# GELU by one ScalarE function instead of square, argument, tangent and product

### What is the reference?

```python
def _L0_ffn_ref(x, ...):
    Wg = dequant_nvfp4(gate_W_packed, gate_scales)      # 4096 x 512
    Wu = dequant_nvfp4(up_W_packed, up_scales)
    Wd = dequant_nvfp4(down_W_packed, down_scales)      # 512 x 4096
    gate = jnp.einsum('th,nh->tn', xt, Wg)
    up = jnp.einsum('th,nh->tn', xt, Wu)
    gelu = jnp.tanh(0.7978845608028654 * (gate + 0.044715 * gate ** 3)) * gate * 0.5 + gate * 0.5
    inter = gelu * up
    out = jnp.einsum('tn,hn->th', inter, Wd)

x = x + _L0_xattn_ref(_layernorm(x), ctx_1024, ...)     # cross attention, 16 heads
x = x + _L0_ffn_ref(_layernorm(x), ...)
```

### What does the change do?

The constants of the tanh form go. `square`, `argument`, `tangent` and `gelu` become one ScalarE activation, `Gelu_apprx_tanh`, of the gate block, put where `square` stood, except the first, which now stands behind the four exponentials of the last attention unit. It signals `gelu` itself. All of VectorE's `argument` and `gelu` calls go, and the factor in `gated` loses its half and one scaling. In the last attention unit VectorE's `transposed_attn(u)` now comes ahead of `gated(0)`.

```diff
-            def square(n):
+            def gelu(n):
...
-                e.activation(gact[n % 3][:, :], gate_source(n), ACT.Square, scale=1.0 / CODE).then_inc(S["g2"], 1)
-
-            def tangent(n):
-                e.wait_ge(S["arg"], n + 1)
-                e.activation(gact[n % 3][:, :], gact[n % 3][:, :], ACT.Tanh, scale=GELU_A * GELU_C / CODE).then_inc(S["tanh"], 1)
+                e.activation(gact[n % 3][:, :], gate_source(n), ACT.Gelu_apprx_tanh, scale=1.0 / CODE).then_inc(S["gelu"], 1)
...
             u = UNITS - 1
-            square(0)
             for h in range(QH):
                 exponential(u, h)
-            tangent(0)
-            square(1)
+            gelu(0)
             transposed_attn(u)
-            tangent(1)
+            gelu(1)
...
-            def argument(n):
-                e.wait_ge(S["g2"], n + 1)
-                e.scalar_tensor_tensor(out=gact[n % 3][:, :], in0=gact[n % 3][:, :], scalar=1.0 / GELU_A, in1=gate_source(n), op0=ALU.add,
-                                       op1=ALU.mult).then_inc(S["arg"], 1)
-
-            def gelu(n):
-                e.wait_ge(S["tanh"], n + 1)
-                e.scalar_tensor_tensor(out=gact[n % 3][:, :], in0=gact[n % 3][:, :], scalar=1.0, in1=gate_source(n), op0=ALU.add,
-                                       op1=ALU.mult).then_inc(S["gelu"], 1)
-
             def gated(n):
...
-                e.scalar_tensor_tensor(out=gact[n % 3][:, :], in0=gact[n % 3][:, :], scalar=0.5 / CODE ** 2, in1=up_source(n),
+                e.scalar_tensor_tensor(out=gact[n % 3][:, :], in0=gact[n % 3][:, :], scalar=1.0 / CODE, in1=up_source(n),
                                        op0=ALU.mult, op1=ALU.mult).then_inc(S["inter"], 1)
...
-            argument(0)
             inverse(u, 0, 1)
...
-            gelu(0)
-            argument(1)
+            transposed_attn(u)
             gated(0)
-            transposed_attn(u)
-            gelu(1)
             gated(1)
...
             for p in range(PAIRS):
...
-                square(n + 2)
-                tangent(n + 2)
+                gelu(n + 2)
...
-                square(n + 3)
+                gelu(n + 3)
```

More of the change, by code:

```diff
@@ L58 @@
 STRIP = P // QH
-GELU_C = 0.7978845608028654
-GELU_A = 0.044715
 CODE = 2.0 ** -14
@@ L76 @@
 d_c0 d_c1 d_c2 dec scaled wh wl
-gate up g2 arg tanh gelu inter ih il down yadd
+gate up gelu inter ih il down yadd
 gprod uprod gev uev gadd uadd sums bh bl dh dl d_r d_rm rebuilt tokens tokens1 th tl
@@ L1113, in scalar_program @@
             inter_hi(1)
-            square(2)
+            gelu(2)
             for h in range(QH):
                 value_hi(NQ - 1, h, LAST_BANKS[h])
-            tangent(2)
             decode_hi(4)
@@ L1121, in scalar_program @@
             inter_hi(2)
-            square(3)
-            tangent(3)
+            gelu(3)
             norm3_hi(0)
             inter_hi(3)
-            square(4)
+            gelu(4)
             norm3_hi(1)
-            tangent(4)
             norm3_hi(2)
             norm3_hi(3)
-            square(5)
-            tangent(5)
+            gelu(5)
             inter_hi(4)
             inter_hi(5)
-            square(6)
+            gelu(6)
             base_hi(0, 0)
-            tangent(6)
             base_hi(0, 1)
             inter_hi(6)
-            square(7)
+            gelu(7)
             base_hi(1, 0)
-            tangent(7)
             base_hi(1, 1)
@@ L1146, in scalar_program @@
                 token_hi(0, 0, j)
-            square(8)
-            tangent(8)
+            gelu(8)
             inter_hi(8)
             down_hi(1, 0)
-            square(9)
-            tangent(9)
+            gelu(9)
             down_hi(1, 1)
@@ L1156, in scalar_program @@
             for n in (10, 11):
-                square(n)
-                tangent(n)
+                gelu(n)
                 inter_hi(n)
-            square(12)
-            tangent(12)
+            gelu(12)
             for j in range(4):
@@ L1164, in scalar_program @@
             inter_hi(12)
-            square(13)
-            tangent(13)
-            square(14)
+            gelu(13)
+            gelu(14)
             inter_hi(13)
-            tangent(14)
             for i in range(2):
@@ L1172, in scalar_program @@
                     block_hi(2, k, i)
-            square(15)
+            gelu(15)
             inter_hi(14)
-            tangent(15)
             for j in range(4):
@@ L1185, in scalar_program @@
                 n = block_index(p, 0)
-                if p > 0:
-                    tangent(n - 1)
                 evict(p, 0, 0)
@@ L1239, in scalar_program @@
                         block_hi(jt + 1, k, 3)
-                square(n + 1)
-                tangent(n + 1)
+                gelu(n + 1)
                 if h == 1 and 1 < p < PAIRS - 1:
@@ L1663, in vector_program @@
             attended(u, 1)
-            argument(2)
             for h in range(QH):
@@ L1667, in vector_program @@
             decode(0, 2)
-            gelu(2)
             for c in range(DC):
@@ L1675, in vector_program @@
             ln2_normalise(last)
-            argument(3)
             ln2_moments(last + 2)
             ln2_normalise(last + 1)
-            gelu(3)
             ln2_moments(last + 3)
@@ L1685, in vector_program @@
             norm3_lo(1)
-            argument(4)
-            gelu(4)
             norm3_lo(2)
@@ L1691, in vector_program @@
             decode(1, 0)
-            argument(5)
             down_add(0)
-            gelu(5)
             down_add(1)
@@ L1699, in vector_program @@
             decode(1, 1)
-            argument(6)
             down_add(4)
             down_add(5)
-            gelu(6)
             down_add(6)
@@ L1707, in vector_program @@
             token_sums(0)
-            argument(7)
-            gelu(7)
             gated(7)
@@ L1713, in vector_program @@
             decode(1, 2)
[L1715 to L1720, removed]
+            gated(8)
             for j in range(3):
@@ L1723, in vector_program @@
             decode(2, 0)
-            active(9)
+            gated(9)
             token_lo(0, 0, 3)
@@ L1727, in vector_program @@
                 down_add(12 + c)
-            active(10)
+            gated(10)
             token_sums(1)
-            active(11)
+            gated(11)
             for c in range(DC):
@@ L1733, in vector_program @@
             decode(2, 1)
-            argument(12)
             token_lo(0, 1, 0)
-            gelu(12)
             gated(12)
@@ L1739, in vector_program @@
             token_lo(0, 1, 2)
-            argument(13)
             token_lo(0, 1, 3)
-            gelu(13)
             gated(13)
-            argument(14)
             for c in range(DC):
                 down_add(20 + c)
-            gelu(14)
             gated(14)
-            argument(15)
             token_lo(1, 0, 0)
-            gelu(15)
             gated(15)
@@ L1769, in vector_program @@
                 if p > 0:
-                    gelu(n - 2)
                     if p == 1:
                         coming_codes(0, 1)
-                    argument(n - 1)
                     gated(n - 2)
-                    gelu(n - 1)
                     gated(n - 1)
@@ L1789, in vector_program @@
                     token_lo(1, 1, 3)
-                    argument(n)
                     down_add(q + 5)
-                    gelu(n)
                     gated(n)
@@ L1831, in vector_program @@
                         down_add(q + 4)
[L1832 to L1837, removed]
+                combine(p, 1, 1)
                 if 0 < p < PAIRS - 1:
                     down_add(q + 5)
-                gelu(n + 1)
                 if p == 0:
@@ L1848, in vector_program @@
                     down_add(q + 6)
-                argument(n + 2)
                 if p == 1:
```

### What did one profiled run look like?

One profiled execution on the slowest core, in us unless ns is written; L12 is line 12 of the kernel. 1 busy time (PEld: TensorE's weight loads), 2 busy tenths in 40 slices (PEclk: granted clock), 3 DMA queues, 4 the chain that ended last, 5 costly groups with the idle time before them and its releaser, 6 DMA issues.

```text
span 1959.9 us, 33435 instructions
## 1 busy us (share of the span) xinstructions
PE 1941.3 (99%) x11292; PEld 1854.1 (95%) x11292; DVE 1587.9 (81%) x2995; ACT 984.4 (50%) x2278; POOL 1078.3 (55%) x1216
## 2 busy tenths in 40 slices
PE   8999999999999999999999999999999999999999
PEld 8899899999999999999999999989999999999999
DVE  7878877787877787877777877888888888888875
ACT  5655555555555555555545553444444444444442
POOL 6755555422433322334222335888888888878871
PEclk9999999999999999999999999999999999999999
DMA  6434443423333334233233333211111111111101
GB/s 213 134 130 157 150 151 108 140 91 103 124 111 97 123 100 127 97 113 126 87 104 108 115 109 100 66 33 44 33 34 33 33 33 33 33 33 33 33 1 68
DMA packets 93512, 174.53 MB, mean 89 GB/s; under 512 B 13264, under 2 KB 49760, under 8 KB 91296
## 3 DMA queue, kind: packets, MB, share of 16 engines
q1 hardware_dynamic: 93344, 172.39, 27.4%
HBM read 139.00 MB, written 33.36 MB: 88 GB/s over the span
## 4 chain that ended last, share of the span: by engine, by line
PE 92%; DVE 4%; issue 2%; POOL 1%; ACT 1%; DMA 0%; SPq 0%; DVEq 0%; ACTq 0%; POOLq 0%
PE psum L429 46%; PE psum L817 19%; PE psum L460 6%; PE psum L493 4%; PE psum L517 4%; PE psum L523 3%; PE psum L518 3%; PE psum L502 3%; PE psum L533 1%; PE psum L590 1%; PE psum L596 0%; PE psum L538 0%; DVE g L1504 0%; DVE ysum L1537 0%; DMA wk_raw<-in_Wk 0%
## 5 line engine op out<-in xcount | busy, mean ns | idle before, releaser
L1880 POOL TENSOR_SCALAR k_ss<-k_ss 122x4 f32<-122x4 f32 x192 | 37.1, 193 | 423.5 <-DVE k_ss L1322 423.4
L922 ACT ACTIVATE work<-psum,stats,q_rstd 100x361 f32<-100x361 f32 x256 | 163.8, 651 | 176.2 <-DVE stats L1367 176.2
L1266 DVE TENSOR_TENSOR kaT_lo<-psum,kaT_hi 128x488 fp32r<-128x488 f32 (+2 forms) x384 | 214.1, 613 | 45.2 <-ACT kaT_hi L865 44.9
L429 PE MATMUL psum<-wk,ctxT_hi 128*122 128x512 f32 x768 | 241.9, 396 | 0.0
L2034 POOL TENSOR_TENSOR inter_lo<-g,inter_hi 128x400 fp32r<-128x400 f32 x127 | 143.2, 1132 | 126.4 <-ACT inter_hi L865 125.5
L865 ACT CAST kaT_hi<-psum 128x488 fp32r<-128x488 f32 (+2 forms) x384 | 178.8, 540 | 57.4 <-PE psum L502 57.4
L1882 POOL TENSOR_TENSOR k_ss<-k_ss,power 122x4 f32<-122x4 f32 x192 | 194.0, 1010 | 16.0
L429 PE MATMUL psum<-inter_hi,down_hi 128*128 128x400 f32 x512 | 176.0, 344 | 2.7 <-DVE ysum L1537 1.2
L1357 DVE TENSOR_REDUCE stats<-psum 100x2 f32<-100x722 f32 x128 | 115.8, 905 | 74.8 <-PE psum L460 74.8
L429 PE MATMUL psum<-inter_lo,down_hi 128*128 128x400 f32 x512 | 175.5, 343 | 0.0
L429 PE MATMUL psum<-inter_hi,down_lo 128*128 128x400 f32 x512 | 175.3, 342 | 0.0
(11 more groups left out here) (271 smaller groups left out, 5958.1 us busy)
## 6 DMA issues: line engine op xcount, KB each, us to landing
head_w<-spill_sq SPq DMA_DIRECT2D x48, 512.0 KB, 3.5
head_w<-spill_so SPq DMA_DIRECT2D x46, 512.0 KB, 3.6
wk<-spill_sk SPq DMA_DIRECT2D x12, 1024.0 KB, 5.0
wv<-spill_sv SPq DMA_DIRECT2D x48, 256.0 KB, 2.8
spill_so<-head_w SPq DMA_DIRECT2D x16, 512.0 KB, 3.0
spill_sq<-head_w SPq DMA_DIRECT2D x14, 512.0 KB, 3.0
wk_raw<-in_ctxT SPq DMA_DIRECT2D x12, 361.0 KB, 4.0
spill_sk<-wk SPq DMA_DIRECT2D x4, 1024.0 KB, 5.9
```

The source lines that it names most:

```text
L429: last = e.matmul(out, a_, b_, start=begins and i == 0, stop=ends and i == len(passes) - 1)
L922: e.activation(attn[h][:, 0:SKV], bank[3 + h][0:SQ, 0:SKV], ACT.Exp, bias=st[:, h:h + 1], scale=rq[:, i * QH + h:i * QH + h + 1], accum_ou ...
L1266: e.tensor_tensor(dst, src, high.bitcast(F32), ALU.subtract).then_inc(S[sem], 1)
```

### How fast was the old version?

| what | before |
|---|---|
| median of three | 1960.84 us |
| profiled execution's own time | 1961.66 us |
| its span | 1959.9 us |
| TensorE (PE) busy | 1941.3 us, 99% |
| VectorE (DVE) busy | 1587.9 us, 81% |
| ScalarE (ACT) busy | 984.4 us, 50% |
| GpSimd (POOL) busy | 1078.3 us, 55% |
| chain that ended last | PE 92%, DVE 4%, issue 2%, POOL 1%, ACT 1% |

### What did the forecast say?

TensorE was taken to set the pace, with gains only where it idles between 1200 and 1350 us. Waits of 4.0 + 0.8 = 4.8 us, with the clock 5.0 us, gave 1960.8 - 5.0 = 1955.8 us, range 1952.5 to 1960.2 us.

### Faster or slower?

The edit saved 0.51% of the run time.

| what | before | after |
|---|---|---|
| median, six executions each | 1960.76 us (1960.14 to 1962.63) | 1950.47 us (1950.35 to 1951.03) |
| span of the profiled execution | 1959.9 us | 1948.7 us |
| VectorE busy | 1587.9 us | 1426.7 us |
| ScalarE busy | 984.4 us | 927.1 us |
| TensorE busy, matmuls | 1941.3 us, 11292 | 1936.0 us, 11292 |

The ratio is 0.9949, with a 95% interval of 0.9939 to 0.9959: 10.3 us faster, twice the 5.0 us that were forecast.

A forecast was written before the change was run, and what follows sets the result against it.

The forecast's parts named there:

- the sum: TensorE's waits from 1200 to 1350 us: 4.0 us for the old GELU's product plus 0.8 us for a VectorE sum, 4.8 us at most.
- The windows that the prediction quoted: TensorE's idle time in the feed-forward stage: 3.6 us from 1200 to 1300 us and 2.9 us from 1300 to 1350 us.
- a few tenths: Clock at 0.99 and 0.98 from 1200 to 1350 us: a stream without gaps may give back a few tenths of a us.
- 1.7 us of chain: In front of TensorE's longest wait, 2.7 us: argument, tangent and product, 0.58 + 0.54 + 0.58 us, all removed.
- the rest of the long wait: What the 1.7 us leave of TensorE's 2.7 us wait: expected to go because VectorE comes sooner to its sum and earlier blocks.
- The way to a slower time: ScalarE prepared anew more than once, stops of 1 to 2 us on TensorE's path, about 1966 us; slower by over 0.2%: 0.05.
- The milder outcome: A wait for weights or token parts right behind the removed ones gives back half: about 1958 us; no chance of its own.

### Why the prediction had the place right and the size wrong

**What held.** The prediction was 1955.8 us, in a range of 1952.5 to 1960.2; the kernel took 1950.47 us. The prediction said that the removed work is worth nothing where TensorE is full. It is so: from 1400 to 1500 us TensorE ran the same 554 matmuls in 100 us while VectorE's load fell from 83.90 to 59.74 us. It placed the gain between 1200 and 1400 us, where TensorE waited for the product that ended the old GELU; those waits, 4.0 us, and the one for a sum queued on VectorE, 0.8 us, are gone. The direction and the place were right.

**The step that failed** was the sum. It added the idle time of two rows of waits of TensorE, 4.0 us for the product that ended the old GELU and 0.8 us for a VectorE sum, called these 4.8 us the most that the waits could give, and took 5.0 us with the clock. The gain was 10.3 us by the medians and 9.9 us in the traces. Terms were too small or missing:
- Idle time: over 1200 to 1400 us it fell by 5.8 us, from 7.18 to 1.39 us. The windows that the prediction quoted already held 6.5 us; a wait for a sum behind the down product, 1.0 us, had been left out.
- Restart: it had no term for what a stop costs beyond the idle time shown. Each costs about 0.26 us more (the longest: 2.74 us shown, 2.91 lost at once and 0.11 at the next start); six stops fewer are 1.6 us.
- End: it had no term for the last blocks. From last product to the end 17.8 us became 16.9. With three copies on ScalarE behind the GELU of the pairs' blocks it is 17.8 again.
- Clock: "a few tenths" were 1.5 us in the profiled execution. Behind the longest wait, 2.74 us, ten matmuls started 0.33 us apart where 0.18 is the pace. The granted clock was 0.83 in those two windows of 5 us, and is 1.00 after. In the times it is less: executions of the kernel before without a fall of the clock took 1960.25 us in the median, 0.4 us less than those whose mean clock was 0.999. That this fits the few tenths is luck: they were not worked out, and the prediction's own rows, a clock of 0.99 over 100 us and of 0.98 over 50 us, point to some 2 us. Without a fall the gain is still 9.8 us, so the clock is not what the sum lacked.

**The main cause.** VectorE's two steps stood inside the chain from gate to GELU, in a list worked in order that was nearly full (45.2 of 50 us from 1250 to 1300 us), so they delayed both their own block and the next one. The new GELU is one instruction on ScalarE and takes both out. With argument and product cut to 16 of 400 columns and all else as in the kernel before, it took 1953.56 us and not 1960.36: 6.8 of the 10 us. The prediction counted 1.7 us of chain, from three durations of 0.58, 0.54 and 0.58 us, and named the relief of VectorE's list only as the reason why the rest of the long wait might go. In the traces the awaited block was ready 5.5 us sooner, counted from the first product of the pairs. In the block ahead of it argument and product took 1.21 and 0.98 us, VectorE waited 0.61 us between them for the tangent, and only behind that came the sum from which the awaited block starts.

**What the rivals were worth.** VectorE's load alone is not it: 256 instructions of about the same length on VectorE that nobody waits for, put into the changed kernel, gave 1952.5 us, 2.1 us more. Length alone is not it either: three dependent copies on ScalarE behind the GELU of the pairs' blocks gave 1955.0 us, 4.55 us more, and they fill ScalarE as well. Together that is 6.6 us by the medians, near the 6.8 us of the shortened steps; by the traces, from the first product of the pairs on, it is 1.8 + 3.9 = 5.7 us. So the split into load and length is not exact. Nor is the new order in the last attention unit the cause: from the gate's first matmul to the first product of the pairs it was 123.5 us before and after. What is left, 3 to 4 us, may be the hand-overs between two lists worked in order, the tangent, or the place of the steps in VectorE's list; these were not taken apart. When load and copies were put back in all blocks the time was 1961.0 us, but 3.9 us of it were a new stop of TensorE at 1160 us that the kernel before does not have, so that match proves little.

**The way to a slower time did not come.** The prediction's strongest rival was that ScalarE has to be prepared anew again and again, between the new function and the copies around it. In the feed-forward part the trace has one preparation (timeline of ScalarE in the kernel after):

```profile
1152.96 0.20 ACT L920 ACTIVATION_READ_ACCUMULATOR work<-psum,stats,q_rstd 100x1 f32 x1
1153.18 1.28 ACT L1032 ACT_TABLE_LOAD   x1
1154.47 0.50 ACT L1032 ACTIVATE g<-psum 128x400 f32<-128x400 f32 x1
```

One load of 1.28 us behind the last exponential, none for the 127 activations that follow among hundreds of casts and copies, and TensorE did not wait for it: it is busy throughout 1150 to 1200 us. The Trainium skill, page "ScalarE: Activation LUTs", section "🔬 Table sets: the hidden batching unit", has cheap functions such as copy in every set; the trace agrees, with one load for 128 activations. The Trainium skill, same page, section "What ACT_TABLE_LOAD costs", gives about 1283 ns for the load, which the trace shows, and about 1380 ns of drain with it, of which the trace shows nothing: the load starts 0.02 us after the instruction ahead ends, and the new function 0.01 us after the load. The milder outcome, that a wait for weights or token parts right behind gives back half of the gain, did not come either: TensorE's only wait left from 1150 to 1400 us is one for GpSimd's low part, 1.4 us, which was 1.1 us before.

### What carries over to other kernels?

Where the bounding engine waits, price the wait by the starts of its instructions around it, not by the idle time that a view prints: here 2.74 us of idle were 3.0 us of time before the clock fell, and 4.5 us with the clock in the execution that was traced. One trace shows one execution: look in the others' clocks and times whether a fall was in them. An instruction inside a chain, on an engine with a nearly full list worked in order, can cost more than its own length, because the next block's start stands behind it. Taking such steps out was worth nothing here where TensorE, the bounding engine, was full, and nearly all of the 10 us where it waited. A restored cost that lands on the old time is no proof until the trace shows that it stops in the old place.

### What did the hardware show that was not expected?

Whether TensorE's clock falls behind a stop was not a matter of the wait's length alone. In the profiled executions it fell from the higher to the lower of its two levels behind 2.74 us (the kernel before) and 2.01 us (three copies behind every GELU), with starts 0.33 us apart for about 3 us. It did not fall behind a single stall of 2.04 us put into the full stream of the changed kernel, nor behind 1.76 us, later in the run with copies behind every GELU. The same kernel does both: the mean granted clock was 1.000 in 9 of 32 executions of the kernel before, and 0.999 or 0.998 in the others. With copies behind every GELU it was 1.000 in 3 of 10 (1957.89 to 1958.65 us) and 0.999 in 7 (1959.76 to 1960.69 us). With the single stall it was 1.000 in 3 of 5 and 0.999 in the 2 slowest. A fall was worth 1.8 us between the medians with those copies and 0.4 us in the kernel before.

A VectorE instruction that reads two SBUF tiles took long even when it was tiny: cut to 16 columns, argument took 575 ns on average with the gate in SBUF, 167 ns with the gate in PSUM. At 400 columns it took 960 and 568 ns. GpSimd was busy 44.0 of 50 us from 1250 to 1300 us in the run with 16 columns. The Trainium skill, page "SBUF — State Buffer", section "🔬 SBUF: two separate sides", says that a VectorE instruction with two SBUF inputs and a GpSimd instruction that reads SBUF take a shared pair of ports whole and in turn. The numbers above fit that, and no run here tested it by itself.
